# Seven half-size products in place of eight in the dense stages, and attention as a stage of its own

**Trace summary.** How to read it: one execution, slowest core, us unless ns; L and a number is a source line. 1 busy time by engine, 2 the same in 40 slices (tenths; PEclk the granted TensorE clock), 3 DMA queues, 4 the chain that set the end, 5 groups by cost and what they waited for, 6 DMA issues and landing times.

```text
span 6143.0 us, 59534 instructions; the slowest of 8 cores (6085.1 to 6143.0 us)
## 1 busy us (share of the span) xinstructions
PE 5551.1 (90%) x25792; PEld 2513.2 (41%) x25792; DVE 1036.8 (17%) x1302; ACT 719.2 (12%) x878; POOL 622.1 (10%) x464
## 2 busy tenths in 40 slices
PE   4767778888888999999999999999999999999997
PEld 2333333333333444444444444444444444444443
DVE  4343235444451000000000000000000000000023
ACT  1111013222221000000000000000000000000011
POOL 1111100000000111111000111000111000111011
PEclk8888889989999999999999999999999999999999
DMA  9999974344345897777683868683686693777687
GB/s 106 120 128 126 111 78 42 39 45 42 35 38 52 86 92 79 76 75 77 91 119 63 82 69 82 95 135 86 69 82 69 86 152 84 75 76 79 98 210 189
DMA packets 1412416, 543.84 MB, mean 89 GB/s; under 512 B 1275200, under 2 KB 1368000, under 8 KB 1412160
## 3 DMA queue, kind: packets, MB, share of 16 engines
q0 software_dynamic: 1334464, 446.72, 67.7%
q1 hardware_dynamic: 77696, 93.32, 5.0%
HBM read 902.80 MB, written 58.72 MB: 157 GB/s over the span
## 4 chain that ended last, share of the span: by engine, by line
PE 82%; DMA 8%; DVE 5%; issue 3%; ACT 1%; POOL 0%; DVEq 0%; ACTq 0%; SPq 0%; POOLq 0%
PE PS L482 19%; PE PS L489 19%; PE PS L515 19%; PE PS L402 7%; PE PS L462 4%; DMA WB<-wv 4%; PE PS L372 3%; DMA WB<-wo 3%; PE PS L378 3%; PE PS L432 2%; DVE R L730 2%; PE PS L434 2%; PE PS L415 1%; PE PS L504 1%; ACT R L552 1%
## 5 line engine op out<-in xcount | busy, mean ns | idle before, releaser
L515 PE MATMUL PS<-R 128*128 128x512 bf16 x5504 | 1203.5, 381 | 25.5 <-DVE R L754 19.8
L482 PE MATMUL PS<-R,WB 128*128 128x512 bf16 x5504 | 1205.0, 380 | 9.7 <-DVE R L754 8.3
L489 PE MATMUL PS<-R,WB 128*128 128x512 bf16 x5504 | 1202.0, 379 | 0.0
L515 PEld LDWEIGHTS PS<-R 128*128 128x128 bf16 x5504 | 541.0, 98 | 687.9 <-issue 48.5
L482 PEld LDWEIGHTS PS<-R,WB 128*128 128x128 bf16 x5504 | 538.4, 98 | 662.9 <-issue 15.6
L489 PEld LDWEIGHTS PS<-R,WB 128*128 128x128 bf16 x5504 | 538.8, 98 | 649.1
L746 DVE TENSOR_TENSOR R<-R 128x1024 bf16<-128x1024 bf16 x86 | 59.5, 692 | 2808.3 <-ACT R L581 2808.3
L462 PE MATMUL PS<-R,WB 128*128 128x512 bf16 x2048 | 449.9, 381 | 32.6 <-DMA WB<-wo 24.8
L402 PE MATMUL PS<-R,WB 128*128 128x512 bf16 x1984 | 436.1, 381 | 19.4 <-DVE R L711 19.4
L552 ACT ACTIVATE R<-PS 128x1024 bf16<-128x1024 f32 (+3 forms) x384 | 299.2, 809 | 791.2 <-PE PS L415 790.2
L233 POOL DMA_DIRECT2D WB<-wgT x84 | 140.9, 1677 | 2099.4 <-PE PS L489 2099.4
(11 more groups left out here) (77 smaller groups left out, 2113.5 us busy)
## 6 DMA issues: line engine op xcount, KB each, us to landing
WB<-wuT POOLq DMA_DIRECT2D x86, 1024.0 KB, 14.2
WB<-wgT POOLq DMA_DIRECT2D x86, 1024.0 KB, 10.1
R<-wdT POOLq DMA_DIRECT2D x48, 1408.0 KB, 18.4
WB<-wk POOLq DMA_DIRECT2D x32, 1024.0 KB, 18.1
WB<-wv POOLq DMA_DIRECT2D x32, 1024.0 KB, 19.2
WB<-wo POOLq DMA_DIRECT2D x32, 1024.0 KB, 14.7
WB<-wq POOLq DMA_DIRECT2D x31, 1024.0 KB, 14.3
sp_hbm<-R SPq DMA_DIRECT2D x96, 256.0 KB, 7.1
```

What stands on the lines that cost most here:

```text
L482: mm = eng.matmul(bank(b * 2 + half), wgb[b][:, d * 128:(d + 1) * 128], xn_own[:, d * 1024 + half * 512:d * 1024 + (half + 1) * 512], star ...
L489: mm = eng.matmul(bank(4 + b * 2 + half), wub[b][:, d * 128:(d + 1) * 128], xn_own[:, d * 1024 + half * 512:d * 1024 + (half + 1) * 512], ...
L515: mm = eng.matmul(bank(l * 2 + half), wdb[k % 3][:, (ii - i0) * 512 + l * 128:(ii - i0) * 512 + (l + 1) * 128], hT[:, ii * 1024 + half * 5 ...
```

**Starting point.**

| what | value |
|---|---|
| time before, median of 2 runs | 6638.29 us (6134.61 to 7141.98) |
| profiled execution: its time | 6144.55 us |
| its span on the slowest core (core 4) | 6143.0 us |
| TensorE matmul busy | 5551.1 us, 90% |
| VectorE / ScalarE / GpSimd busy | 17% / 12% / 10% |
| granted TensorE clock, all cores | 0.958 to 0.964 |
| share of the chain of waits that is TensorE's | 82% (DMA 8%, VectorE 5%) |
| VectorE reciprocal of 128x512 | 64 of 3358 ns |

**Computes.**

```python
x = L0_attn_x                                  # (4, 2048, 4096) float32
xn = _layernorm(x, axis=-1)
# attention: 32 heads, 8 key/value heads, head size 128, causal
q, k, v = xn @ Wq, xn @ Wk, xn @ Wv            # then split into heads
q, k = _apply_rope(q, cos, sin), _apply_rope(k, cos, sin)
scores = q k^T / sqrt(128);  scores = where(causal, finfo.min, scores)
s = (softmax(scores) @ v) @ Wo
# feed-forward, 4096 -> 11008 -> 4096, integer weights with scales
g = (xn @ w_gate.T) * s_gate
u = (xn @ w_up.T) * s_up
f = ((silu(g) * u) @ w_down.T) * s_down
return x + s * silu(f)
```

**Change tried.** The dense stages (query, gate, up, down, output) are cut into jobs. A job makes a 256-row by 1024-column block of the result as four blocks of 128 x 512, from a 2 x 2 split of both operands, by seven products (Strassen-Winograd) instead of eight. Five sums of the weights' blocks are formed on VectorE for every job; the sums of the activations' blocks are formed once and stay in SBUF as seven operands; eight additions or subtractions in f32 on VectorE and three copies on ScalarE combine the seven products. Gate and up are done in full, with the seven forms of h stored to HBM; down then runs in four segments over 11, 11, 11 and 10 pairs of row blocks and reloads them. The order of stages is keys and values, queries (stored to HBM), gate and up, down, attention, output. Keys and values load each weight once. Attention has no dense work beside it; weighted sums run four pairs behind the scores, the banks of sums are doubled, and the one over the sums is `Ln` then `Exp` of the negative on ScalarE. Masks are a VectorE product, as before. x's statistics are `bn_stats`, the evictions of transposed x are on ScalarE. Weights are laid out in memory by job, contiguous for each partition.

```diff
-QSZ = [22, 22, 21, 21]
+NP = 43
+SEGN = [11, 11, 11, 10]
+RING = 18
+NQ = 16                       # jobs: 16 query, 86 gate/up, 64 down, 16 output
+J_GU = NQ
+J_D = NQ + 2 * NP
+J_O = J_D + 64
+NJ = J_O + 16
 @block.gpsimd
+    def raw_load(J):
+        if J < 2:
+            eng.wait_ge(S["pe_v"], 32)
+        else:
+            eng.wait_ge(S["pe_prod"], 7 * (J - 2) + 4)
+            eng.wait_ge(S["dv_ws"], 5 * (J - 2) + 5)
...
+        eng.dma_start(raw(J), src).then_inc(raw_in[J % 2], 16)      # 128 x 8192, f32 to bf16
...
+    for k in range(7):                                             # between gate/up and down
+        if k == 4:
+            raw_load(J_D + 1)
+        eng.wait_ge(S["pe_prod"], 7 * (J_D - 1) + k + 1)
+        h_load(k, 0, 11)
...
+        if q == 15 and s < 3:                                      # between segments of down
+            for k in range(4):
+                eng.wait_ge(S["pe_prod"], 7 * J + k + 1)
+                h_load(k, *LATE[s + 1])
 @block.tensor
+    def product(J, k, lhs):
...
+        if J >= 1 and k in (1, 3, 4):
+            eng.wait_ge(S["ac_e"], 3 * (J - 1) + {1: 1, 3: 2, 4: 3}[k])
+        elif J >= 1 and k in (2, 5, 6):
+            eng.wait_ge(S["dv_c"], 8 * (J - 1) + {2: 1, 5: 4, 6: 7}[k])
+        elif J >= 2 and k == 0:
+            eng.wait_ge(S["dv_c"], 8 * (J - 2) + 8)
+        if kind(J) == "D" and (J - J_D) % 16 == 0:
+            eng.wait_ge(h_in[k], 16 * (1, 3, 5, 8)[seg_of(J)])
+        for c in range(nchunk(J)):
...
+            mm = eng.matmul(bank((7 * J + k) % 8), lhs[:, c * 128:(c + 1) * 128], opnd(k, u),
+                            start=(c == 0), stop=(c == nchunk(J) - 1))
+        mm.then_inc(S["pe_prod"], 1)
+    def job(J):
+        eng.wait_ge(S["dv_ws"], 5 * J + 1)
+        product(J, 0, wsum(J, 0))
...
+    for n in range(NPAIR):
+        scores(n)
+        if n >= LAG:
+            weighted(n - LAG)
...
 @block.scalar
+    def one_over(n):
...
+        eng.wait_ge(S["pe_pv"], n + 1)
+        if G >= 2:
+            eng.wait_ge(S["dv_ctx"], G - 1)
+        eng.activation(rbc(G), bank(4 + 2 * (G % 2)), AF.Ln).then_inc(S["ac_rbc"], 1)
+        eng.wait_ge(S["ac_rbc"], 2 * G + 1)
+        eng.activation(rbc(G), rbc(G), AF.Exp, scale=-1.0).then_inc(S["ac_rbc"], 1)
 @block.vector
-        eng.reciprocal(rbc, bank(6)).then_inc(S["dv_ctx"], 1)
+    for J in range(J_O):
+        nxt = J + 1 < J_O
+        if nxt:
+            sums(J + 1, 0)         # 128 x 2048 bf16, a sum of two blocks of job J+1's weights
+        c_21(J)                    # 1 addition of a bank to a copy, 128 x 512 f32
+        c_12(J)                    # 2
+        if nxt:
+            sums(J + 1, 1)
+            sums(J + 1, 2)
+        c_1(J)                     # 3
+        if nxt:
+            sums(J + 1, 3)
+        c_11(J)                    # 1
+        if nxt:
+            sums(J + 1, 4)
+        c_22(J)                    # 1
+        if kind(J) == "Q":
+            for b in range(4):
+                q_rope(J, b)       # 3 products f32 x bf16 and 1 sum, 128 x 512
+        elif kind(J) == "U":
+            h_post(J)
+        elif kind(J) == "D":
+            p_post(J)
```

More of the change, by code:

```diff
@@ L110, in build_nc @@
[L110 to L132, removed]
@@ new lines, in build_nc @@
+        raw_in = [S["raw0"], S["raw1"]]
+        q_out = [S["q_out0"], S["q_out1"], S["q_out2"], S["q_out3"]]
+        h_out = [S["h_out0"], S["h_out1"]]
+        h_in = [S["h_in%d" % k] for k in range(7)]
+        p_in = [S["p_in0"], S["p_in1"]]
+        p_out = [S["p_out0"], S["p_out1"]]
+        kv_in = [S["kv_in0"], S["kv_in1"]]
+        q_in = [S["q_in0"], S["q_in1"]]
+        xf_in = [S["xf_in%d" % k] for k in range(4)]
+        o_out = [S["o_out%d" % k] for k in range(4)]
+        PSb = PS.bitcast(BF16)
@@ L150, in bank, with reg, tail, tail2 @@
+        EAb = EA.bitcast(BF16)
+        RGf = RG.bitcast(F32)
+        SUMf = SUMS.bitcast(F32)
+        def reg(k):
+            return RG[:, k * REG:k * REG + 16 * KB]
+        def tail(u):
+            o = (u // 2) * REG + 16 * KB + (u % 2) * 512
+            return RG[:, o:o + 512]
+        def tail2(r):
+            return RG[:, r * REG + 16 * KB:r * REG + 18 * KB]
+        def tail2f(r):
+            o = (r * REG + 16 * KB) // 2
+            return RGf[:, o:o + 512]
         def bank(i):
@@ L151, in bank, with raw @@
             return PS[:, i * 512:(i + 1) * 512]
[L153 to L164, removed]
+        def raw(J):
+            return RAW[:, (J % 2) * 8192:(J % 2) * 8192 + 512 * nchunk(J)]
@@ new lines, in wk_load @@
+            def wk_load(h):
+                if h < 3:
+                    eng.wait_ge(S["pe_tr"], 4 * (14 + h))
+                else:
+                    eng.wait_ge(S["pe_k"], 4 * (h - 2))
+                eng.dma_start(ring(16 + h), wk[h, :, :]).then_inc(ring_in[(16 + h) % 3], 16)
+            x_load(0)
+            x_load(1)
+            wv_load(0)
+            for n in range(2, 16):
+                x_load(n)
+            for h in range(3):
+                wk_load(h)
+            eng.wait_ge(S["pe_v"], 16)
@@ new lines, in _ @@
+            EARLY = {1: [(11, 7)], 2: [(22, 7)], 3: [(33, 3), (36, 4)]}
+            LATE = {1: (18, 4), 2: (29, 4), 3: (40, 3)}
+            for J in range(J_D, J_O):
+                s, q = seg_of(J), (J - J_D) % 16
+                if q == 15 and s < 3:
+                    for k in range(4):
+                        eng.wait_ge(S["pe_prod"], 7 * J + k + 1)
+                        h_load(k, *LATE[s + 1])
+                    raw_load(J + 2)
+                    for k in range(4, 7):
+                        eng.wait_ge(S["pe_prod"], 7 * J + k + 1)
+                        h_load(k, *LATE[s + 1])
+                    continue
+                raw_load(J + 2)
+                if q == 1 and s < 3:
+                    if s == 0:
+                        eng.wait_ge(h_out[0], 16 * 22)
+                        eng.wait_ge(h_out[1], 16 * 21)
+                    for k in range(7):
+                        for p0, n in EARLY[s + 1]:
+                            h_load(k, p0, n)
@@ L346, in _, with v_store @@
-            eng.wait_ge(o_out[0], 16 * 16)
-            eng.wait_ge(o_out[1], 16 * 16)
+            eng.dma_start(own_cs[:], tab_own).then_inc(S["tab_in"], 16)
+            eng.dma_start(oth_cs, tab_oth).then_inc(S["tab_in"], 16)
+            def v_store(i):
+                half, n = i // 16, i % 16
+                eng.wait_ge(S["ac_v"], i + 1)
+                eng.dma_start(v_hbm[half * 4:half * 4 + 4, :, n * 128:(n + 1) * 128].rearrange("h p d -> p h d"),
+                              tail(7 + i % 3).rearrange("p (h d) -> p h d", d=128)).then_inc(v_out[i % 3], 16)
@@ new lines, in k_store @@
+            def k_store(i):
+                grp = K_GROUPS[i % 4]
+                eng.wait_ge(S["dv_kr"], 4 * (i + 1))
+                eng.dma_start(k_hbm[i // 4, :, grp * 512:(grp + 1) * 512], tail(4 + i % 3)).then_inc(k_out[i % 3], 16)
+            for i in range(16):
+                v_store(i)
+            for i in range(16):
+                k_store(i)
+            for i in range(16, 32):
+                v_store(i)
+            for i in range(16, 32):
+                k_store(i)
+            for J in range(NQ):
+                for b, (a, t) in enumerate(BLOCKS):
+                    eng.wait_ge(S["dv_qr"], 16 * J + 4 * (b + 1))
+                    eng.dma_start(q_hbm[2 * J + a, :, t * 512:(t + 1) * 512], tail(4 + b)).then_inc(q_out[b], 16)
@@ new lines, in _, with xf_load @@
+            kv_load(1)
+            for h in range(NH):
+                if h % 4 == 3 and h // 4 + 2 < KVH:
+                    eng.wait_ge(S["pe_pv"], 12 * (h + 1))
+                    kv_load(h // 4 + 2)
+                if h + 2 < NH:
+                    eng.wait_ge(S["pe_sc"], 12 * (h + 1))
+                    q_load(h + 2)
+            def xf_load(J, b):
+                a, t = BLOCKS[b]
+                hc = 2 * (J - J_O) + a
+                if J > J_O:
+                    eng.wait_ge(o_out[b], 16 * (J - J_O))
+                eng.dma_start(tail2f(b), x_ownT[hc * 128:(hc + 1) * 128, t * 512:(t + 1) * 512]).then_inc(xf_in[b], 16)
+                eng.dma_start(MISC[:, b * 512:(b + 1) * 512],
+                              p_hbm[J - J_O, :, (2 * a + t) * 512:(2 * a + t + 1) * 512]).then_inc(xf_in[b], 16)
@@ L350, in _ @@
+            for b in range(4):
+                eng.wait_ge(o_out[b], 16 * 16)
         @block.tensor
@@ new lines, in v_rows @@
+            def v_rows(i):
+                half, n = i // 16, i % 16
+                if half == 0:
+                    eng.wait_ge(S["ac_xev"], 4 * (n + 1))
+                if i >= 2:
+                    eng.wait_ge(S["ac_v"], i - 1)
+                for c in range(DC):
+                    if n == 0 and c % 8 == 0:
+                        eng.wait_ge(wv_in[c // 8], 16 * (half + 1))
+                    o = (c % 16) * 512 + (n % 4) * 128
```

(196 more changed lines are left out.)

1072 lines of the change are left out of this document (456 added, 616 removed).

**Outcome.** Faster: a run takes 18.5% less time than it did.

The changed kernel takes 0.815 of the time before (95% interval 0.812 to 0.818). The profiled execution took 4989.43 us, with a span of 4987.8 us on its slowest core, against 6144.55 us before: 1155 us less. (In several executions one die runs at a lower granted clock; the median over all 11, 5155.79 us, holds some of them, so that its closeness to the 5150 us predicted is chance, and the ratio and all that follows compare undisturbed ones.)

What follows compares the result with a forecast made beforehand. TensorE was taken to bound the kernel: 3950 us of dense matmuls + 50 stalls + 610 keys and values + 470 attention + 100 loads + 15 tail = 5195, taken as 5150 for a rising clock; range 4970 to 5370, 8 times in 10.

Steps and rivals of the forecast that it cites:

- all three groups of terms: Dense stages (3950 us of matmuls, 50 stalls, 100 loads between gate/up and down, 15 tail), keys and values 610, attention 470.
- seven products in place of eight: Dense stages without keys and values: 20,608 matmuls and 192 injections become 18,032 matmuls; some 606 us leave the path.
- VectorE beside it: Dense jobs: VectorE's sums and combinations take 12.5 us of a 24.5 us job, query rotations 10 more; they fit, barely.
- The dense stages' terms: Query, gate, up, down, output: 3950 us for 18,032 matmuls, plus 50 of stalls, 100 of loads, 15 of tail.
- 50 us of stalls: Allowance of 50 us for stalls, added to the dense stages' 3950 us of matmuls.
- 100 us of reloads of h: Between gate/up and down: seven 1.4 MB loads, each some 15 us against a 3.5 us product, 70 us; segments 30 more.
- a tail of 15: The tail of the kernel, put at 15 us.
- The weight load: Dense jobs: 2 MB takes some 27 us and has 35, from the fourth product to the end of the next job.
- the rival in which loads pace the jobs: Loads or VectorE, not TensorE, pace the dense jobs: about 6740 us; a slower kernel was given 0.05.
- Keys and values: Keys' stage: TensorE's 550 us at the low clock, most of 280 us idle lost by loading half the bytes: 610 us.
- Attention: Attention alone: 450 us of TensorE, ScalarE just under with 310 and about 75 for `Ln` and `Exp`; 470 us with waits.

**Why the prediction was right, and where its sum was too long.**

The prediction foresaw a faster kernel, paced by TensorE, and that is what the runs show. The measured 4990 us are in its range, 20 us above the lower end. Its 5150 us (its terms gave 5195) are 160 above, and all three groups of terms erred to the long side: the dense stages by 153 us, attention by 32 and keys and values by 22.

**The main cause: seven products in place of eight.** The step was that TensorE bounds the dense stages and that 2768 matmuls fewer, 2576 of them by Strassen's scheme and 192 injections, take some 606 us off the path. Right: with the eighth product put back, as a repeated one, the changed kernel took 536 us more on a core of equal clock, and TensorE's busy time rose by 563 us. That is the largest single piece of the 1155 us gained. The dense stages together went from 4695 to 3962 us, 733 less. At the 0.2158 us that a matmul takes in them, 597 are the matmuls; the other 136 are in the main waits of the kernel before that are gone, 97 us for VectorE, mostly to empty down's banks between its blocks of columns, and 25 us for output weights. With contiguous weights alone these 25 us were gone as well.

**VectorE beside it.** The step was 12.5 us of VectorE in a full job of 24.5 us and 10 more in a query job, so that all fit, barely there. Right: a sum of blocks took 1.22 us and a combination 0.69, 11.6 us a job, and VectorE was busy for 334 of the 394 us of the query stage and 1133 of 2079 in gate and up. With the sums formed twice, 974 us more of VectorE, the kernel took 127 us more: 51 of them in the query stage, 6 in gate and up, and 48 in output, where VectorE's other work for a job also left too little room for it.

**The dense stages' terms: mis-sized.** Matmuls at 0.219 us each, 50 us of stalls, 100 us of reloads of h and a tail of 15 made 4115 us; the stages took 3962. First, 0.219 us was a group's busy time over its count in the kernel before, which takes in the modelled end of the last matmul of each unbroken run and the slower ones behind a wait. In the changed kernel one full job of 112 matmuls follows the other at 24.17 us (the line that starts at 2704.97 against the one at 2680.80):

```profile
2680.80 7.07 PE L521 MATMUL PS<-RG,RAW 128*128 128x512 bf16 x32
2687.70 17.43 PE L521 MATMUL PS<-RG,SUMS 128*128 128x512 bf16 x78
2704.97 7.07 PE L521 MATMUL PS<-RG,RAW 128*128 128x512 bf16 x31
```

that is 0.2158 us each, and 3891 us for 18,032. The Trainium skill (TensorE: Matmul & The Clock Gate, "Wait — 56ns, not 53.3ns?") states 215.7 ns from start to start for 512 columns at 2.4 GHz; the trace agrees. Second, the stalls came to under 60 us in all where 150 were set: waits of 21.6 us for h, 27.9 for sums of down's blocks and 4.5 at the start. The seven loads of h do not stand in TensorE's way one after the other, as the 100 us had it. The weight load was taken at the rate of loads in small pieces, 27 us for 2 MB, and landed in 15.9; so the rival in which loads pace the jobs had no room.

**Keys and values.** The step was 610 us, TensorE's 550 at the low clock with most idle time gone because half the bytes or less are loaded. It took 588. The size was near, but the reason named was a small part, so that the closeness is in part luck. In the kernel before TensorE was idle for 258 us of this stage and waited 42.8 of them for weights. With contiguous weights, at equal bytes, this wait was gone and the stage 31 us shorter; starting the load, statistics and normalisation of each x tile earlier gave 83 more. The greater part of the idle time, 169 us, was TensorE waiting for VectorE's normalisation, 9.11 us for each of 12 tiles, since VectorE's work for the tile stood in program order behind the step before. What gave the remaining 103 us was not tried part by part. And the low clock was no given: it rose from 0.85 to 0.93 when those gaps closed, and stands at 0.95 in the changed kernel.

**Attention.** The step was 450 us of TensorE, ScalarE just under it, and 470 with waits. It took 438, with 397 busy. The 450, which came from 900 us of TensorE less 450 of query matmuls, were read a little low: the stretch begins at 860 us, and 33 of the 450 lie before it; by the first matmuls of the stages attention's own were busy for 463 us before. The same matmuls took 397 in a stretch with a clock of 0.99 in place of 0.92 and with fewer breaks; how the 66 us divide between the two is not shown. The prediction counted `Ln` and `Exp` as a cost on ScalarE, rightly (367 us busy there), but did not say what takes away the waits of before, 81 us for the division of the group before and 57 for ScalarE's `Exp`. It is not the reciprocal's move: with the reciprocal back on VectorE the kernel took the same time within its interval (0.820 of before against 0.815), attention 433 us. It is the doubled banks: with one pair of banks the stage took 713 us in place of 438, and all 63 groups waited, 3.4 us each. That is more than the 643 us of before, where query matmuls stood between the heads and 32 groups waited for a division: attention as a stage of its own gains only with the second pair. That the weighted products run four pairs behind the scores was part of both, and its share is not shown.

**What to carry to other kernels.**

Where TensorE is busy for over 95% of a stage and VectorE idles, an eighth less matmul work bought with sums on VectorE comes through almost in full (536 of 563 us here), as long as every sum and combination fits in one job's time and enough banks and buffers stand between them. Before a slow unit is blamed for a wait, look whether a second buffer or an earlier place in the order hides it: the reciprocal of 3.35 us cost nothing with two pairs of banks, and `Ln` and `Exp` cost 3.4 us a group with one. Size matmul streams by the distance between starts in an uninterrupted stretch, and a load by the shape of its pieces.

**What the runs showed of the hardware.**

- Gaps of TensorE are paid twice. Waits of 212 us in attention with one pair of banks came with a granted clock of 0.87 in place of 0.99 over the stage, and 89 us more of busy time for the same matmuls. In the keys' stage the clock rose from 0.85 to 0.93 when 110 us of waits for the normalisation of x went. The Trainium skill (TensorE: Matmul & The Clock Gate, "What's actually happening") says that the clock is throttled by default and activity releases it; the trace agrees with that order of things.
- A cast load of 1 MB in pieces of 128 elements landed in 10.1 to 19.2 us before (medians, by tensor) and in 8.0 to 15.5 us when contiguous for each partition. GpSimd's busy time for issuing them fell with it, from 622 to 244 us in the whole kernel.
- `Ln` and `Exp` alternate 64 times in attention without a table load between them: ScalarE has three loads of 1283 ns in the whole trace, before the statistics of x, before the first `Silu` and before attention's first `Exp`. The Trainium skill (ScalarE: Activation LUTs, "Table sets: the hidden batching unit") states that one set holds both; the trace agrees.
